# Edge loop of a four-layer graph network: the second layer's bias of every second tile written into PSUM by ScalarE instead of multiplied in by TensorE

**Profile.** The page is one execution under the profiler, slowest core; times in us unless marked ns, Lnnn a source line. Parts: engine busy times, 40 slices in busy tenths (PEclk is TensorE's granted clock), DMA queues, the critical chain, the costliest instruction groups (busy, mean ns, idle before and its releaser), DMA issues.

```text
span 798.8 us, 13098 instructions
## 1 busy us (share of the span) xinstructions
PE 742.2 (93%) x3681; PEld 558.6 (70%) x3682; DVE 617.5 (77%) x1121; ACT 430.1 (54%) x845; POOL 290.7 (36%) x297
## 2 busy tenths in 40 slices
PE   6898888989899997999999999999999989789995
PEld 5666676564357435888888888888888844548774
DVE  7989777998646517999998999999999726664677
ACT  3444211351543106788888888888887615554340
POOL 2411301001220067766656665666660002154120
PEclk9999999999999999999999999999999989769998
DMA  9621404104000368777755555656560202000001
GB/s 237 217 95 66 141 1 162 49 2 145 27 0 1 132 163 214 188 182 175 171 123 120 118 121 116 130 110 127 117 130 11 80 1 60 1 0 1 1 0 53
DMA packets 42156, 75.65 MB, mean 95 GB/s; under 512 B 12771, under 2 KB 17275, under 8 KB 41742
## 3 DMA queue, kind: packets, MB, share of 16 engines
q0 software_dynamic: 18448, 46.33, 26.2%
q1 hardware_dynamic: 23678, 28.93, 11.6%
HBM read 67.65 MB, written 7.60 MB: 94 GB/s over the span
## 4 chain that ended last, share of the span: by engine, by line
PE 74%; DVE 17%; ACT 4%; issue 3%; DMA 1%; POOL 0%; DVEq 0%; ACTq 0%; SPq 0%; POOLq 0%
PE banks L758 9%; PE banks L1034 8%; PE banks L1023 8%; PE banks L1022 8%; PE banks L1021 8%; PE banks L999 4%; PE banks L764 4%; PE banks L766 3%; PE banks L765 3%; PE banks L787 2%; PE banks L1040 2%; PE banks L1016 2%; PE banks L1005 2%; PE banks L1004 2%; DVE bn_st L1227 2%
## 5 line engine op out<-in xcount | busy, mean ns | idle before, releaser
L428 POOL DMA_INDIRECT WA<-dst_table,idx_now x68 | 112.8, 1659 | 20.7 <-issue 20.7
L1023 PE MATMUL banks<-w_hi,h_lo 128*128 128x512 f32 x272 | 108.0, 397 | 0.0
L1022 PE MATMUL banks<-w_lo,h_hi 128*128 128x512 f32 x272 | 107.8, 396 | 0.0
L1021 PE MATMUL banks<-w_hi,h_hi 128*128 128x512 f32 x272 | 107.6, 396 | 0.0
L419 POOL DMA_INDIRECT WA<-src_table,idx_now x68 | 73.7, 1084 | 36.7 <-POOL idx_now L415 26.3
L1034 PEld LDWEIGHTS banks<-oh,mB 128*128 128x128 f32 x600 | 77.7, 192 | 8.1 <-issue 2.3
L1034 PE MATMUL banks<-oh,mB 128*128 x600 | 74.6, 269 | 1.7 <-issue 1.7
L1508 DVE SCALAR_TENSOR_TENSOR mB<-uB,banks 128x512 f32<-128x512 f32 x68 | 46.7, 687 | 21.9 <-ACT uB L652 20.8
L1023 PEld LDWEIGHTS banks<-w_hi,h_lo 128*128 128x128 f32 x272 | 51.6, 190 | 11.9
L1022 PEld LDWEIGHTS banks<-w_lo,h_hi 128*128 128x128 f32 x272 | 51.5, 189 | 12.0
L787 PE MATMUL banks<-oh_cnt,oh_src 128*128 128x512 f32 x136 | 50.1, 451 | 8.9 <-DVE oh_cnt L1258 8.8
(11 more groups left out here) (283 smaller groups left out, 1798.3 us busy)
## 6 DMA issues: line engine op xcount, KB each, us to landing
WA<-in_L_gnn_W SPq DMA_DIRECT2D x6, 1024.0 KB, 6.4
eaT<-eaT_dram SPq DMA_DIRECT2D x34, 128.0 KB, 2.6
WA<-in_L_gnn_W POOLq DMA_DIRECT2D x4, 1024.0 KB, 10.2
eaT_dram<-eaT_out SPq DMA_DIRECT2D x3, 1280.0 KB, 4.4
WA<-in_L_gnn_Ws SPq DMA_DIRECT2D x3, 1024.0 KB, 5.5
WA<-in_edge_attr SPq DMA_DIRECT2D x2, 768.0 KB, 10.2
WA<-src_table,idx_now POOLq DMA_INDIRECT x68, 3.6
WA<-dst_table,idx_now POOLq DMA_INDIRECT x68, 4.9
```

The costliest lines, as they stand in the source:

```text
L428: eng.indirect_dma_start(out=G[:, 2 * k + j, :], out_offset=None, in_=dst_table, in_offset=bass.IndirectOffsetOnAxis(ap=idx_now[:, k, 2 + ...
L1021: eng.matmul(to, hi, w2_hi[:, c, :], start=False, stop=False)
L1022: eng.matmul(to, hi, w2_lo[:, c, :], start=False, stop=False)
L1023: mm = eng.matmul(to, lo, w2_hi[:, c, :], start=False, stop=(c == NT - 1))
```

**Timings so far.**

| what | value |
|---|---|
| time, median of 3 runs | 802.57 us (797.75 to 804.09) |
| profiled execution: own time, span | 800.37 us, 798.8 us |
| busy: PE, DVE, ACT, POOL | 742.2 (93%), 617.5 (77%), 430.1 (54%), 290.7 us (36%) |
| chain that ended last, by engine | PE 74%, DVE 17%, ACT 4% |
| twelve second-layer products of all tiles (L1021 to L1023) | 3 x 272, 396 ns each as recorded |
| scatter products (L1034) | 600 |
| ScalarE's exponentials of the two layers | 598 ns (L647), 581 ns (L667) |

**Task.**

```
h        = mish(concat(x[src], x[dst], edge_attr) @ W1 + b1)
messages = mish(h @ W2 + b2)            # 8704 x 512
agg      = segment_sum(messages, dst)   # 512 x 512
```

**Modification.** For the even tiles ScalarE copies a row-broadcast of the bias, loaded into a spare row buffer ahead of the loop, into bank 2 at the end of its step; TensorE waits for it (`biased`) and accumulates the twelve products onto it. The odd tiles keep the bias product. The signal that a scatter is done moves, for even tiles, from the bias product to the first of the twelve. A semaphore `dlog_done` is merged into `dinv_ready` to make room for the new one.

```diff
@@ sync
+            eng.wait_ge(s["x1_ready"], NT)
+            eng.dma_start(brow[:, L1B2, :], spread("L1_gnn_b2")).then_inc(s["w2_in"], 16)
@@ ScalarE, end of step(n, q)
+                if start_sums:
+                    eng.wait_ge(*((s["mishB"], n - 3) if finish else (s["u_x"], 2)))
+                    eng.activation(bank[2][:, :], brow[:, L1B2, :], ACT.Copy).then_inc(s["biased"], 1)
+
+            eng.wait_ge(s["w2_in"], 32)
@@ ScalarE, loop
             with eng.Fori(2, QUADS) as i:
                 for q in range(4):
-                    step(4 * i + q, q)
+                    step(4 * i + q, q, start_sums=q % 2 == 0)
@@ TensorE, second_layer
-                need(eng, s["mishB"], n - 1)
                 to = bank[2 + p][:, :]
-                mm = eng.matmul(to, ones_r[:, :], b2_rows[:, :], start=True, stop=False)
-                if scattering:
-                    mm.then_inc(s["scattered"], 1)
+                if p == 0:
+                    eng.wait_ge(s["biased"], pair + 1)
+                else:
+                    need(eng, s["mishB"], n - 1)
+                    mm = eng.matmul(to, ones_r[:, :], b2_rows[:, :], start=True, stop=False, skip_group_check=True)
+                    if scattering:
+                        mm.then_inc(s["scattered"], 1)
                 for c in range(NT):
                     hi, lo = h_hi[:, k, c, p * P:(p + 1) * P], h_lo[:, k, c, p * P:(p + 1) * P]
-                    eng.matmul(to, hi, w2_hi[:, c, :], start=False, stop=False)
-                    eng.matmul(to, hi, w2_lo[:, c, :], start=False, stop=False)
-                    mm = eng.matmul(to, lo, w2_hi[:, c, :], start=False, stop=(c == NT - 1))
+                    mm = eng.matmul(to, hi, w2_hi[:, c, :], start=False, stop=False, skip_group_check=True)
+                    if p == 0 and c == 0 and scattering:
+                        mm.then_inc(s["scattered"], 1)
+                    eng.matmul(to, hi, w2_lo[:, c, :], start=False, stop=False, skip_group_check=True)
+                    mm = eng.matmul(to, lo, w2_hi[:, c, :], start=False, stop=(c == NT - 1), skip_group_check=True)
                 mm.then_inc(s["preB"], 1)
```

More of the change, by code:

```diff
@@ L198, in gnn_stack_kernel @@
             ea_in0 ea_in1 ea_in2 ea_in3 ea_hi ea_lo src_hot dst_hot counted ea_evac ea_out
-            counts ct_taken ct_digits cT_ready mask_ready unmask_ready deg_ready dlog_done dinv_ready
+            counts ct_taken ct_digits cT_ready mask_ready unmask_ready deg_ready dinv_ready biased
             ln_stats ln_mv ln_log ln_rstd ln_nb h_ready hT_ready hT_taken hT_low
@@ L236, in gnn_stack_kernel @@
         B1, B4, GAMMA, BETA, L2B2 = range(5)
-        SPARE = (G2, BE2, B1, B4)
+        SPARE = (None, BE2, B1, B4)
+        L1B2 = G2
         LN_IN0, LN_A, LN_B, LN_IN1, LN_C, LN_IN2, LN_IN3, LN_L3 = range(8)
@@ L579, in _ @@
             eng.wait_ge(s["deg_ready"], NT)
-            eng.activation(dlog[:, :], deg[:, :], ACT.Ln, bias=1.0).then_inc(s["dlog_done"], 1)
-            eng.wait_ge(s["dlog_done"], 1)
+            eng.activation(dlog[:, :], deg[:, :], ACT.Ln, bias=1.0).then_inc(s["dinv_ready"], 1)
+            eng.wait_ge(s["dinv_ready"], 1)
             eng.activation(dinv[:, :], dlog[:, :], ACT.Exp, scale=-0.5).then_inc(s["dinv_ready"], 1)
@@ L636, in _, with step @@
                 eng.activation(v[:, t, :], bank[t][:, :], ACT.Copy).then_inc(s["qtab_taken"], 1)
-            def step(n, q, first=True, split=True, second=True, finish=True):
+            def step(n, q, first=True, split=True, second=True, finish=True, start_sums=False):
                 p = q % 2
@@ L681, in _ @@
             for n in range(2, 8):
-                step(n, n % 4, split=n >= 3, second=n >= 3, finish=n >= 4)
+                step(n, n % 4, split=n >= 3, second=n >= 3, finish=n >= 4, start_sums=n % 2 == 0)
             with eng.Fori(2, QUADS) as i:
                 for q in range(4):
-                    step(4 * i + q, q)
+                    step(4 * i + q, q, start_sums=q % 2 == 0)
             for n in range(T, T + 4):
-                step(n, n % 4, first=False, split=n == T, second=n < T + 3)
+                step(n, n % 4, first=False, split=n == T, second=n < T + 3, start_sums=n == T)
             eng.wait_ge(s["agg_ready"], 1)
@@ L1006, in first_layer, with second_layer @@
                 mm.then_inc(s["preA"], 1)
-            def second_layer(n, q, scattering=True):
+            def second_layer(n, q, pair, scattering=True):
                 p, k = q % 2, q // 2
@@ L1061, in _, with step @@
                 clear(bank[4 + t][:, :])
-            def step(n, q, quad, g, g_use, first=True, scatters=True, second=True):
+            def step(n, q, quad, g, g_use, pair, first=True, scatters=True, second=True):
                 if scatters:
@@ L1068, in step @@
                 if second:
-                    second_layer(n - 3, (q - 3) % 4, scattering=scatters)
+                    second_layer(n - 3, (q - 3) % 4, pair, scattering=scatters)
             for n in range(8):
@@ L1075, in _ @@
                     eng.wait_ge(s["u_x"], NT - 1)
-                step(n, n % 4, n // 4, n // 2, 0, scatters=n >= 6, second=n >= 3)
+                step(n, n % 4, n // 4, n // 2, 0, (n - 3) // 2, scatters=n >= 6, second=n >= 3)
             with eng.Fori(1, T // 8) as i:
                 for j in range(8):
-                    step(8 * i + j, j % 4, 2 * i + j // 4, j // 2, i)
+                    step(8 * i + j, j % 4, 2 * i + j // 4, j // 2, i, 4 * i + (j - 3) // 2)
             for n in range(T // 8 * 8, T + 6):
@@ L1083, in _ @@
                     node_share(0, 3, hT)
-                step(n, n % 4, n // 4, n % 8 // 2, n // 8, first=n < T, second=n < T + 3)
+                step(n, n % 4, n // 4, n % 8 // 2, n // 8, (n - 3) // 2, first=n < T, second=n < T + 3)
             for t in range(NT):
@@ L1580, in _ @@
             eng.wait_ge(s["l2_in"], 96)
-            eng.wait_ge(s["dinv_ready"], 1)
+            eng.wait_ge(s["dinv_ready"], 2)
             def scale_t1(t):
```

**Forecast.** TensorE (4.78 us a tile) and the ScalarE-VectorE loop (4.85 us) were taken as nearly equal bounds. At most 7.8 us saved returns as waiting, long tiles cost 2.8 us: no change, a touch slow, 804.5 us, range 797 to 811.

**Outcome.** About level: a run takes 0.40% more time than it did.

Side by side, 19 runs each, the changed kernel takes 801.92 us (median) and the kernel before 798.36 us: ratio 1.0040, 95% interval 1.0027 to 1.0054. That is 3.2 us more (0.004 x 798.36), 2.2 to 4.3 us by the interval; the medians themselves lie 3.6 us apart.

The account below looks back on a forecast made before the run.

Parts of the forecast that it names:

- The saved product: Edge loop, TensorE: 34 bias products of 0.23 us taken off, 7.8 us at most, with the saving coming back as waiting.
- copies that come early: Edge loop: ScalarE's copies ready in time, up to 7.8 us won, about 795 us; faster by over 1% given 0.06.
- ScalarE has room for the copy: ScalarE in the edge loop: waits of 0.33 and 0.43 us, 0.76 together, hold a copy of about 0.58 us.
- A stall of 0.45 us at the copy: Second layer of every second tile: TensorE waits about 0.45 us for ScalarE's copy, against 0.23 us saved.
- strongest way to a slower kernel: Stall less saving paid in all 34 pairs, ScalarE delayed: 8.5 us and more, about 812 us; slower by over 1% 0.19.
- The wait ties TensorE to ScalarE and takes its lead for the long tiles: Edge loop: TensorE held to 4.85 us a tile, no lead kept; seven long tiles cost about 0.4 us more each, 2.8 us.
- The rest, ahead of the loop, is off the path: Before the edge loop: one more row loaded, claimed to lie off the path, with no time given.

**Why the prediction was nearly right.**

The prediction was no change within 1%, a touch to the slow side. Measured was a ratio of 1.0040 (1.0027 to 1.0054), about 3.2 us slower. (The 804.5 us that it named stood on a first median of 802.57 us for the kernel before; 19 runs gave 798.36.) The main cause is TensorE's new wait for ScalarE's copy, not the copy's work. With the copy made but nobody waiting for it, and the bias products of the even tiles left out, the kernel took 0.9995 (0.9977 to 1.0014) of the time before; with the wait, 1.0040. With all products kept, the copy alone gave 0.9995 and the copy with the wait 1.0093 (1.0076 to 1.0109).

- **The saved product is worth next to nothing in the loop: right, and more so than said.** The prediction had TensorE's 0.23 us come back as waiting, yet allowed up to 7.8 us for copies that come early. With copy, wait and products of the even tiles all left out the kernel took 1.0001 (0.9982 to 1.0019), and 50 tiles were 1.0 us shorter in the profile. TensorE was busy almost without a gap, but two paces were nearly equal: 50 tiles, six of them long, are 50 x 4.78 + 6 x 0.87 = 244.2 us of products for TensorE, and ScalarE and VectorE, who hand each other a tile in about 4.86 us, take 242.9 to 243.1 us for 50 tiles where none is long. Measured were 244.95 us. What is taken off TensorE soon meets the other pace.
- **ScalarE has room for the copy: right.** With the products kept and the copy made unwaited, 0.9995 (0.9974 to 1.0016).
- **A stall of 0.45 us at the copy, paid once and not anew in each pair: right in kind.** The prediction's strongest way to a slower kernel, 812 us, had it paid in every pair. Past the start of the loop the longest recorded wait for a copy was 0.33 us, and ten of them took 1.8 us in all.
- **The wait ties TensorE to ScalarE and takes its lead for the long tiles: right, and near in size.** The estimate was 0.4 us more for each of seven long tiles (sixteen scatter products instead of eight), 2.8 us. A long tile costs time where TensorE starts its scatter products too short a time, its lead, ahead of ScalarE's second-layer exponential. In the changed kernel all six long tiles among 50 are paid, with 0.50 to 0.60 us each, 3.3 us together; in the kernel before only the two where TensorE's lead was below 1.2 us, 0.8 us together. That is 0.42 us more for each of the six. Cutting every tile to one scatter window took 3.38 us off the changed kernel's 50 tiles (246.44 to 243.06), and then the loops of the two kernels differ by 0.13 us, so the wait costs nothing where no tile is long.
- **What the prediction lacked in the loop: the kernel before has other slow rounds, and the change loses them.** The 50 tiles differ by 1.49 us (244.95 against 246.44) and not by 2.5. A round, from one second-layer exponential on ScalarE to the next, takes 4.8 to 4.9 us as a rule. In five rounds of the kernel before, 5.01 to 5.23 us long, operations of VectorE run long (0.56 to 0.70 us instead of 0.42 or 0.48) and hold ScalarE up; together the five lose about 1.4 us. The changed kernel has none of them; a sixth, of 5.1 us, stands in both. The same rounds stand away from the long tiles in the kernel without copy and products, so the long tiles do not make them. Why the change loses them is open. GpSimd's preparation of gathers waits for TensorE's first layer (27 waits, 49.3 us in all, before), so TensorE's place in time also moves the gathers, and the longest of VectorE's operations stand beside a gather; that the wait moves the two apart was not tested.
- **"The rest, ahead of the loop, is off the path": the step that was missed.** The loaded row costs nothing that shows, but the first copy stands in ScalarE's list behind the third tile's step. TensorE waits 3.22 us for it, then works for some 3 us at a lower granted clock, and the fill of the loop, up to the first exponential of the second layer, grows from 13.81 to 15.15 us, 1.3 us. It is there in all three kernels with the wait (15.14 to 15.59 us) and in none of the five without it (13.67 to 14.23 us). Not all of it lasts: the kernel before has a like gap one pair later and takes 0.75 us more from the first to the eleventh such exponential (49.11 against 48.36).

In the two profiles the stage, from its first transposition to its last exponential, is 2.44 us longer in the changed kernel (341.82 against 339.38): 1.34 in the fill, less 0.75 in the next ten tiles, 1.49 in the 50 tiles, and 0.36 behind them, where the seventh long tile stands. This lies within the interval of the measured difference (2.2 to 4.3 us), but it is one execution of each. So the forecast was right on the wait and the long tiles, and by luck on the sum: the dearer start and the lost slow rounds, neither of them in it, partly cancel.

The profiled spans alone (798.8 and 799.3 us) would have told less: the profiled execution of the kernel before ran its first products of a stage at 205 to 212 us at a granted clock of 0.76, the other at 1.00, and its 64 products there took 29.43 against 27.73 us. That is 1.7 us which the change has no part in.

The Trainium skill, page "Perfetto Trace Analysis", section "Identifying the Most-Contended Engine", says that busy time of matmuls is no good measure of how near TensorE is to its limit, and proposes the busy share of weight loads beside the achieved arithmetic. Here neither share told what a saving is worth: from 360 to 642 us matmuls were busy for 281.1 and weight loads for 246.4 of 282 us (87%) before, and 34 products fewer in the whole loop gave no measurable time, because another pair of engines keeps nearly the same pace.

**What to carry to other kernels.**

An engine without idle time may still be only level with the others, and work taken off it then buys little; leave the work out altogether first, and see whether the time moves, before paying for its transfer to another engine. A wait on an engine that works its list in order ties the waiter to that place in the list: here it cost nothing while all steps were equal, and appeared at the long steps, for which the lead was kept, and at the first step, when the list was still behind. Look at the fill of a loop by itself, and ask of each slow round which engine it waited for before giving it a cause.

**What the runs showed of the hardware.**

- After 3.2 us without work at the start of the loop TensorE's granted clock was 0.83 in the next 1.8 us and 0.50 (1.2 GHz) in the 2.5 us behind them, and twelve products took 4.26 instead of about 2.8 us. After the shorter gap of 0.35 us in the kernel before it was 1.00; after a gap of 2.34 us there, one pair later, it was 0.58 in 2.5 us, but after a gap of 2.22 us at the same place in the kernel without copy and products it stayed at 1.00.
- ScalarE's copy of 128x512 took 594 ns into PSUM and 623 ns into SBUF (medians of 34). The Trainium skill, "ScalarE: Activation LUTs", section "Step-by-step: what each stage is for", calls PSUM the faster target for ScalarE; the runs agree, by 5%.
- Some rounds of the kernel before took 5.2 us on ScalarE's list with VectorE late. In the one from 479.93 to 485.16 us two of VectorE's operations were long, the one-hot matrix with 0.70 us (0.48 as a rule) and the clamp with 0.63 us (0.42), beside a gather that GpSimd issued in 2.00 us. The one-hot matrix took 0.69 or 0.70 us four times in that kernel's 68 tiles, and never more than 0.50 us in the changed kernel's:

```profile
479.05 0.70 DVE L1510 TENSOR_SCALAR oh<-iota_n,dst_f 128x512 f32<-128x512 f32 x1
480.87 0.63 DVE L1527 TENSOR_SCALAR eB<-eB 128x512 f32<-128x512 f32 x1
```
```profile
479.80 2.00 POOL L428 DMA_INDIRECT WA<-dst_table,idx_now  x1 [0.30 <-issue]
```

  The Trainium skill, "SBUF — State Buffer", section "Who interferes with whom", says that VectorE's tensor_scalar can hold a port that it shares with GpSimd, and that one of the two then waits. The rows fit that, but no run here took the gathers away, so it isn't shown.
